# Causal attention of a twelve-stage network, rebuilt around turned scores and one reciprocal a batch

## The chip, the cores and the metric

The program runs on one core of a Trainium2 chip. The metric is device time in microseconds (us) from the start of the execution to its end; lower is better. The engines are TensorE (PE, with its weight loads shown apart as PEld), VectorE (DVE), ScalarE (ACT), GpSimd (POOL) and SyncE (SP, which here only issues DMAs).

## The reference, cut to what matters

The network has twelve stages over x, 4096 tokens of 128 numbers, seen here as 8 batches (`NB`) of 512 tokens (`T`). The change touches one stage, the fifth, causal attention with 16 heads, keys of 8 numbers and values of 64, on the normalised x, with the residual added:

```python
def _layernorm(x, axis=-1, eps=1e-05):
    m = jnp.mean(x, axis=axis, keepdims=True)
    v = jnp.var(x, axis=axis, keepdims=True)
    return (x - m) / jnp.sqrt(v + eps)

def _L1_attn_ref(x, Wq, Wk, Wv, Wo):
    HEADS, D_MODEL, D_V = (16, 128, 64)
    D_K = D_MODEL // HEADS
    ...
    scores = jnp.einsum('bhqd,bhkd->bhqk', q, k) / scale
    causal = jnp.triu(jnp.ones((T, T), dtype=bool), k=1)
    scores = jnp.where(causal, jnp.asarray(-jnp.inf, scores.dtype), scores)
    attn = jax.nn.softmax(scores, axis=-1)
    ctx = jnp.einsum('bhqk,bhkd->bhqd', attn, v)
    out = ctx.transpose(0, 2, 1, 3).reshape(B, T, HEADS * D_V)
    return out @ Wo
```

## The kernel before, in words

`stage_L1_attn` runs two stages one after the other; between stages all engines meet at a barrier. The first, `prep`, normalises x, transposes it and writes the transposed x to HBM (`XNT`). The second, `attention(kind="causal")`, walks 8 batches. A batch is 64 units: 4 tiles of 128 queries times 16 heads, tile by tile. A unit of tile `it` sees `(it + 1) * 128` keys (`width`), so a row of queries costs 128, 256, 384 or 512 keys.

What a unit does, and on which engine: TensorE multiplies a head's queries by the keys twice (`kA` and `kB`, bf16 pieces of the keys, L1031 and L1032), queries on the partitions. VectorE adds the mask and takes the row minimum of the negated scores in one pass (L1288). ScalarE takes the exponential and the row sum (L1194). TensorE transposes the probabilities 128 by 128 (L1052), VectorE copies them out of PSUM to `pT` (L1298), and TensorE multiplies: a 128x128 piece of `pT` is the stationary operand, 64 value columns stream past it (L1079). Scores of unit u, transposes of u-3 and values of u-5 stand next to each other in TensorE's order. After each tile VectorE inverts the 16 row sums (L1313) and scales the tile (L1315), TensorE transposes it (L1107), VectorE copies it (L1327) and TensorE multiplies by `wo` (L1115). The projections of the next batch stand between units 12 and 60. GpSimd cuts queries and keys of the next batch into bf16 pieces (L836 to L846).

In the traces an fp32 product is two records; one of bf16, and an fp32 transpose, is one. The lists of instructions below name the tensors `a_9_...`; the profile drops the number.

A sibling is already in the program, `heads_attention` (stage 11, rows named L1636 to L1838). It has no mask, values of 8 numbers, and works in slots: scores of slot n+7 (for the maxima only), turned scores of slot n (keys on the partitions), values of slot n-2. Its heads lie at partitions 0, 32, 64 and 96, so that products of several heads run side by side.

Of the kernel before, what the change touches and what calls it, by code (L numbers as in the profile page):

```python
# [683 lines left out]
def attention(nc, name, W, kind, xnt, S, X, out):  # L684

    key = {"rel": "A0", "block": "A1", "causal": "A2", "plain": "A3"}[kind]
    DV = 64 if kind == "causal" else HD  # L690
    VW = HEADS * DV
    NV = TILES * VW // 512 if kind == "causal" else TILES
    QK = 8
    block_kind = kind == "block"
    added = kind in ("rel", "causal")
    U = TILES * 4 if block_kind else TILES * HEADS
    PERT = U // TILES
    OB = 2 if kind == "causal" else 1
    OT = VW // 128
    projected = kind != "rel"  # L700
    TURN, VALUES = 3, 5
    late = VALUES - 3 + (0 if kind == "causal" else 2)


    ahead = not block_kind

    split = kind in ("plain", "causal")
    BUF = 2 if ahead else 1  # L710
    between = [u for u in range(12, U) if (u - 12) % 16 < 9][:QK + NV] if ahead else []
    with Stage(nc, name) as st:
        ident = st.sb("ident", [128, 128])
        wq = st.sb("wq", [128, 4, 128])
        wk = st.sb("wk", [128, 4, 128])
        bq = st.sb("bq", [128, 4])
        bk = st.sb("bk", [128, 4])
        wv = st.sb("wv", [128, VW])
        xT = st.sb("xT", [128, 2, T])
        xt = st.sb("xt", [128, 2, TILES, D])  # L720
        q = st.sb("q", [128, BUF, 4, 4, T], BF16 if split else F32)
        if split:
            kA = st.sb("kA", [128, BUF, 4, T], BF16)
            kB = st.sb("kB", [128, BUF, 4, T], BF16)
            staged = st.sb("staged", [128, 8, T])
            whole = st.sb("whole", [128, 4, T], BF16)
            taken = st.sb("taken", [128, 8, T], BF16)
            bias_n = st.sb("bias_n", [128, 8])
            scale_n = st.sb("scale_n", [128, 1])

            rest = st.sb("rest", [128, 2, T])
            second = st.sb("second", [128, 2, T], BF16)
            keys_split = st.sem("keys_split")
            dve_step = st.sem("dve_step")
            slots = st.sb("slots", [128, 5])
            staged_done = st.sem("staged_done")
            split_done = st.sem("split_done")
            pool_step = st.sem("pool_step")
            bias_scaled = st.sem("bias_scaled")
        else:  # L740
            k_ = st.sb("k", [128, BUF, 4, T])
        wide = kind == "causal"
        if wide:
            va = st.sb("va", [128, BUF, TILES, VW])
        else:
            va = st.sb("va", [128, BUF, TILES, HEADS, 32])
            oU = st.sb("oU", [128, 2, T])
        p = st.sb("p", [128, 4, T])
        pT = st.sb("pT", [128, 3, T])
        nm = st.sb("nm", [128, 4, 4])  # L750
        rs = st.sb("rs", [128, TILES, HEADS])
        ri = st.sb("ri", [128, 2, HEADS])
        o = st.sb("o", [128, 2, VW])
        xo = st.sb("xo", [128, 2, TILES, D])
        psP = [st.ps(f"psP{i}") for i in range(2)]
        psS = [st.ps(f"psS{i}") for i in range(2)]
        psT = [st.ps(f"psT{i}") for i in range(2)]
        psO = [st.ps("psO", [128, 512 * OB])] if wide else [st.ps(f"psO{i}") for i in range(2)]
        if added:
            t = st.sb("t", [128, 4, T])  # L760
        if kind in ("causal", "block"):
            mask = st.sb("mask", [128, T])
        if block_kind:
            ident16 = st.sb("ident16", [128, 128], BF16)
            mask16 = st.sb("mask16", [128, T], BF16)
            mask_cast = st.sem("mask_cast")
        if kind == "rel":
            far = st.sb("far", [128, 2])
            kl = st.sb("kl", [128, BUF, 4, T // 2])
            kr = st.sb("kr", [128, BUF, 4, T // 2])  # L770
            pos = st.sb("pos", [128, TILES, 2, T])
        if kind != "causal":
            bv = st.sb("bv", [128, VW])
        if projected:
            wo = st.sb("wo", [128, OT, D])
            oT = st.sb("oT", [128, 2, VW])
            if kind != "causal":
                bo = st.sb("bo", [128, D])
        const_in = st.sem("const_in")
        x_in = [st.sem(f"x_in{s}") for s in range(2)]  # L780
        res_in = [st.sem(f"res_in{s}") for s in range(2)]
        in_free = st.sem("in_free")
        res_free = st.sem("res_free")
        proj_done = st.sem("proj_done")
        q_copied = st.sem("q_copied")
        qk_copied = st.sem("qk_copied")
        v_copied = st.sem("v_copied")
        scores_ready = st.sem("scores_ready")
        added_done = st.sem("added_done")
        max_done = st.sem("max_done")  # L790
# [60 lines left out]
        with nc.Block() as block:  # L851
            @block.sync
            def _(sp):
# [9 lines left out]
                if split:  # L863
                    const(slots[:], W["slots"])
# [4195 lines left out]
```

## Time and profile before

| | us |
|---|---|
| median of 3 runs | 5618.48 |
| lowest, highest | 5617.89, 5765.51 |
| the profiled execution | 5562.71 |
| its span in the trace | 5560.5 |
| mean granted TensorE clock | 0.786 |

The page's busy shares over the span are PE 70%, PEld 49%, DVE 50%, ACT 33%, POOL 36%, but they average over twelve stages with different limits. A granted clock of 1.00 in a stretch means 2.4 GHz throughout and 0.50 means 1.2 GHz throughout; values between are a mixture in time of the two.

### The profile page before, as it was taken

The numbers are of one execution on the slowest core, as the hardware profiler recorded it, in microseconds if no ns is written. First come the engines' busy times: TensorE is split into PE (matmuls) and PEld (weight loads), VectorE is DVE, ScalarE is ACT, GpSimd is POOL, SyncE is SP. The second block draws the span as 40 slices with busy tenths as digits, with TensorE's granted clock in tenths as the row PEclk, the third lists the DMA queues.
The fourth block names the chain that finished last, engine by engine and source line by source line (L and its number), as shares of the span: only waits on it lengthen the run. The fifth ranks groups of instructions, "written<-read, shape, count | busy, mean of one in ns | idle before, by whom it ended". The sixth has DMA issues, their size and how long they took to land. (4 is left out here: it accounts for less than half of the span.)

```text
span 5560.5 us, 86698 instructions
## 1 busy us (share of the span) xinstructions
PE 3882.8 (70%) x28466; PEld 2723.2 (49%) x28506; DVE 2796.4 (50%) x7339; ACT 1846.3 (33%) x3943; POOL 2024.0 (36%) x2114
## 2 busy tenths in 40 slices
PE   6819999997938355888888686528543763688756
PEld 4705666665826233777777554427222642122234
DVE  4424555554426345555555555425442652577571
ACT  1604444442712124444444221204110411366511
POOL 4842222213844356544444043544003433211114
PEclk9958999998969657988988788559765765799955
DMA  5447888883420221000000001242103333211134
GB/s 158 57 118 226 244 248 261 242 246 123 82 34 10 89 27 47 7 7 7 7 7 7 26 4 60 46 108 22 53 0 124 75 90 77 71 68 56 38 94 97
DMA packets 462952, 467.58 MB, mean 84 GB/s; under 512 B 46390, under 2 KB 429820, under 8 KB 461788
## 3 DMA queue, kind: packets, MB, share of 16 engines
q1 hardware_dynamic: 374076, 384.55, 22.7%
q0 software_dynamic: 83840, 69.21, 7.8%
q10 hardware_dynamic: 4608, 8.39, 0.4%
q8 instruction: 235, 3.85, 0.3%
q14 instruction: 193, 1.58, 0.1%
HBM read 265.01 MB, written 222.18 MB: 88 GB/s over the span
## 5 line engine op out<-in xcount | busy, mean ns | idle before, releaser
L1194 ACT ACTIVATE a_p<-a_t,a_nm 128x512 f32<-128x512 f32 (+3 forms) x512 | 290.5, 567 | 530.0 <-DVE a_nm L1288 529.4
L1079 PE MATMUL a_psO<-a_va,a_pT 128*128 128x64 f32 x2560 | 377.4, 283 | 66.4 <-DVE a_o L1315 66.4
L3808 DVE CUSTOM_DVE_ANT_0 a_t<-a_psR,a_pos 128x512 f32<-128x512 f32 x512 | 332.2, 686 | 168.3 <-DMA a_pos<-PR 59.8
L3701 ACT ACTIVATE a_pT<-a_psR 128x1024 f32<-128x1024 f32 x256 | 262.3, 1024 | 431.8 <-PE a_psR L3615 431.7
L1079 PEld LDWEIGHTS a_psO<-a_va,a_pT 128*128 128x128 f32 x2560 | 363.4, 211 | 71.9 <-DVE a_o L1315 53.3
L1288 DVE CUSTOM_DVE_ANT_0 a_t<-a_psS,a_mask 128x512 f32<-128x512 f32 (+3 forms) x512 | 250.4, 489 | 267.2 <-PE a_psS L1032 240.4
L1801 DVE TENSOR_REDUCE a_mx<-a_psR 128x2 f32<-128x1024 f32 x256 | 300.9, 1219 | 97.2 <-PE a_psR L1640 86.0
L1732 ACT ACTIVATE a_pT<-a_psR 128x1024 f32<-128x1024 f32 x256 | 261.1, 1025 | 217.8 <-PE a_psR L1658 214.4
L3609 PE MATMUL a_psR<-a_ident,a_t 128*128 128x128 f32 x2048 | 297.5, 291 | 9.1 <-ACT a_pT L3701 7.3
L1298 DVE COPY a_pT<-a_psT 128x512 f32<-128x512 f32 (+3 forms) x512 | 251.7, 492 | 81.9 <-PE a_psT L1052 11.0
L3609 PEld LDWEIGHTS a_psR<-a_ident,a_t 128*128 128x128 f32 x2048 | 233.5, 147 | 91.3 <-issue 47.3
L4004 POOL DMA_INDIRECT X<-m_ys,m_xi x156 | 249.6, 1600 | 72.2 <-issue 58.5
L4466 POOL DMA_INDIRECT X<-m_ys,m_xi x156 | 246.3, 1579 | 54.7 <-issue 45.3
L3501 POOL CAST a_mz<-a_mx 128x8 bf16<-128x8 f32 x64 | 14.0, 219 | 650.7 <-DVE a_mx L3808 596.5
L1052 PE MATMUL a_psT<-a_ident,a_p 128*128 128x128 f32 x1280 | 244.1, 291 | 2.4 <-ACT a_p L1194 0.8
L3817 DVE COPY a_rp<-a_psR 128x766 f32<-128x766 f32 (+1 forms) x128 | 113.7, 888 | 230.4 <-PE a_psR L3570 220.4
L4081 PE MATMUL m_psX<-m_ident,m_xs 128*128 128x128 f32 x156 | 54.5, 355 | 218.3 <-DMA m_xs<-XS 218.3
L320 PE MATMUL p_psY<-p_ident,p_y 128*128 128x128 f32 x128 | 35.7, 434 | 239.3 <-DVEq L259 239.3
L1052 PEld LDWEIGHTS a_psT<-a_ident,a_p 128*128 128x128 f32 x1280 | 176.1, 152 | 53.0 <-issue 8.1
L103 POOL DMA_DIRECT2D X<-a_xo x32 | 17.8, 557 | 461.7 <-DVE a_xo L1336 461.1
L2106 PE MATMUL a_psS<-a_prB,a_ident 128*128 128x256 f32 x512 | 141.0, 439 | 62.1 <-DVE a_prB L2265 62.1
L1031 PE MATMUL a_psS<-a_kA,a_q 128*128 128x128 bf16 (+3 forms) x472 | 150.2, 320 | 34.1 <-POOLq L942 17.7
(550 smaller groups left out, 10325.8 us busy)
## 6 DMA issues: line engine op xcount, KB each, us to landing
PR<-a_rp SPq DMA_DIRECT2D x96, 766.0 KB, 5.6
a_pos<-PR SPq DMA_DIRECT2D x64, 768.0 KB, 6.8
a_pos<-PR SPq DMA_DIRECT2D x64, 512.0 KB, 6.3
XS<-in_XS_fill_dram SPq DMA_DIRECT2D x8, 2574.0 KB, 12.6
m_xs<-XS SPq DMA_DIRECT2D x32, 528.0 KB, 5.5
PR<-a_rp SPq DMA_DIRECT2D x32, 510.0 KB, 5.1
r_wgu<-in_L_wgu_dram SPq DMA_DIRECT2D x64, 192.0 KB, 2.4
m_x<-X SPq DMA_DIRECT2D x16, 512.0 KB, 6.2
```

The costliest lines, as they stand in the source:

```text
L1052: ins = pe.transpose(psT[u % 2][:, j * 128:(j + 1) * 128], p[:, u % 4, j * 128:(j + 1) * 128], ident[:])
L1079: ins = pe.matmul(psO[0][:, h * DV:(h + 1) * DV], pT[:, u % 3, j * 128:(j + 1) * 128], va[:, qs, j, h * DV:(h + 1) * DV], start=(j == 0), ...
L1194: ins = a.activation(p[:, u % 4, 0:L], src[:, 0:L], ACT.Exp, bias=nm[:, u % 4, 0:1], scale=-1.0, accum_out=rs[:, it, h:h + 1])
L1288: v.tensor_tensor_reduce(out=t[:, u % 4, 0:L], in0=psS[u % 2][:, 0:L], in1=plus, scale=1.0, scalar=3e38, op0=ALU.add, op1=ALU.min, accum_o ...
L1298: v.tensor_copy(pT[:, u % 3, 0:width(it)], psT[u % 2][:, 0:width(it)]).then_inc(turned_copied, 1)
L1732: a_.activation(pT[:, n % PTB, 2 * pair:2 * pair + 2], psR[x % RING][:], ACT.Exp).then_inc(exp_done, 1)
L1801: v.tensor_reduce(mx[:, u // 4 % 2, u % 4, 2 * pair:2 * pair + 2], psR[x % RING][:], AX.X, ALU.max, negate=True).then_inc(max_done, 1)
L3609: pe.matmul(ps[:, e, j * 128:(j + 1) * 128], t[:, n % 4, 2 * pair + e, j * 128:(j + 1) * 128], ident[:], start=(j == 0), stop=False, is_tr ...
L3701: a_.activation(pT[:, n % PTB, 2 * pair:2 * pair + 2], psR[ring["T", n, pair] % RING][:], ACT.Exp).then_inc(exp_done, 1)
L3808: v.tensor_tensor_reduce(out=t[:, n % 4, g], in0=psR[ring["S", n, pair] % RING][:, e], in1=pos[:, it, g], scale=1.0, scalar=-3e38, op0=ALU ...
L4004: pool.indirect_dma_start(out=full, out_offset=bass.IndirectOffsetOnAxis(ap=xi[:, j:j + 1], axis=0), in_=ys[:, j], in_offset=None, compute ...
L4466: pool.indirect_dma_start(out=full, out_offset=bass.IndirectOffsetOnAxis(ap=xi[:, j:j + 1], axis=0), in_=ys[:, j], in_offset=None, compute ...
```

## The change

`causal_attention` takes the place of `prep` and `attention(kind="causal")`; all other stages stay. What it does:

- The normalisation moves into the stage. x is loaded once, normalised on VectorE (with GpSimd's power for the root), transposed on TensorE and never written to HBM.
- Queries and keys are cut into three bf16 parts each by four GpSimd instructions for all heads. SyncE lays the parts out in HBM (12 DMAs a batch) and brings them back (4 DMAs), so that one head has its products of parts in 48 partitions, two heads at partitions 0 and 64.
- A slot is two heads (`e` = 0, 1) and one step of keys: step 0 has 512 columns, step 1 has 384, step 2 has 256 and 128 together. A batch has 24 slots (8 pairs of heads by 3 steps), the stage 192.
- Masked scores are used for the maxima only: the mask enters by a product with the identity (L997, L1000), the maximum is VectorE's (L1226, L1228, L1229). GpSimd cuts the maxima into bf16 parts (L944 to L947); TensorE adds them to the queries as extra rows (L1079, L1081) and ScalarE copies the result (`qT`).
- Turned scores (L1028) are keys by queries with the maximum already subtracted, and unmasked. ScalarE's exponential writes `pT` from them directly; no transpose and no copy.
- In the diagonal blocks GpSimd then zeroes the later keys in place with `affine_select` (L934), 2x128 numbers a partition in steps 0 and 1, 4x128 in step 2.
- Values (L1051): the value columns, 64, are stationary, up to 512 columns of `pT` stream; the two heads lie in the two column halves. Sums of the probabilities come from products with a column of ones for two pairs at once (L1056), in every second pair.
- Once a batch VectorE inverts all 16 x 512 sums (L1237), a DMA writes them to HBM and four bring them back spread over the partitions (`spreadi`, 2 MB), and eight VectorE products scale the heads (L1243). Then four output products.

The core of the diff (removed lines left out, since the section on the kernel before prints them):

```diff
+def causal_attention(nc, name, W, X, SPREAD, INV):
+    LEAD, BEHIND = 7, 2
+    PAIRS, DV = HEADS // 2, 64
+    SLOTS = 3 * PAIRS
+    RING = 5
+    PTB = 7
+    STATS_AT, NORM_AT, SCALE_AT = 18, 21, 9
+    TASK = {(0, 0): ("n", 0), (1, 0): ("q", 0), (3, 0): ("k", 0)}
+    TASK.update({(i, 0): ("v", j) for j, i in enumerate((12, 13, 15, 16, 18, 19, 21, 22))})
+    TASK.update({(18 + k, 1): ("y", k) for k in range(TILES)})
...
+    def ring(n, what, e):
+        if n < 0:
+            return 2 * (n + LEAD) + e
+        if n < both:
+            return 2 * LEAD + 4 * n + (2 if what == "T" else 0) + e
...
+                def spread_inverse(b):
+                    if b >= 1:
+                        sp.wait_ge(inverse_in, 64 * b)
+                    sp.wait_ge(inverted, PIECES * (b + 1))
+                    sp.dma_start(INV, ri[0:128:8]).then_inc(inverse_out, 16)
...
+                def clear_later(n):
+                    c, buf = n % 3, n % PTB
+                    pool.wait_ge(exp_done, 2 * n + 2)
+                    if c < 2:
+                        dst, pattern = pT[:, buf, :, 0:128], [[0, 2], [1, 128]]
+                    else:
+                        dst = pT[:, buf].rearrange("p e (w k) -> p e w k", w=2)[:, :, :, 0:128]
+                        pattern = [[0, 2], [0, 2], [1, 128]]
+                    pool.affine_select(out=dst, in_=dst, pattern=pattern, base=0, channel_multiplier=-1,
+                                       compare_op=ALU.is_ge, fill=nothing).then_inc(masked, 1)
...
+                def values(n):
+                    b, m, c = n // SLOTS, n % SLOTS // 3, n % 3
+                    s, P, buf = b % 2, n // 3, n % PTB
+                    pe.wait_ge(masked, n + 1)
...
+                    for j in tiles:
+                        L = T - 128 * j
+                        for e in range(2):
+                            h = (2 * m + e) * DV
+                            ins = pe.matmul(psO[64 * e:64 * e + 64, 128 * j:T], va[:, s, j, h:h + DV],
+                                            pT[:, buf, e, at[j]:at[j] + L], start=(j == 0), stop=(j == 3))
+                    for j in tiles if m % 2 else ():
+                        L = T - 128 * j
+                        for g in range(4):
+                            ins = pe.matmul(psD[32 * g:32 * g + 32, 128 * j:T], ones[:, m // 2],
+                                            pT[:, (n - 3 if g < 2 else n) % PTB, g % 2, at[j]:at[j] + L],
+                                            start=(j == 0 and m == 1), stop=(j == 3 and m == PAIRS - 1), skip_group_check=True,
+                                            tile_position=(0, 32 * g))
...
+                for n in range(FIRST, LAST):
+                    if task(n, 0):
+                        misc(n, 0)
+                    if 0 <= n + LEAD < NS:
+                        scores(n)
+                    if 0 <= n < NS:
+                        turned(n)
+                    if 0 <= n - BEHIND < NS:
+                        values(n - BEHIND)
+                    if task(n, 1):
+                        misc(n, 1)
...
 def stage_L1_attn(nc, W, X, S):
-    prep(nc, "p3", W, X, S["XNT"])
-    attention(nc, "a2", W, "causal", S["XNT"], S, X, X)
+    causal_attention(nc, "a2", W, X, S["PAIRS"], S["INV"])
```

The order on TensorE before, in the third tile of a batch (`psS` scores, `psT` transposes, `psO` values, `psP` output): two units of one head each.

```order
L1031 MATMUL a_9_psS<-a_9_kA,a_9_q 128x384
L1032 MATMUL a_9_psS<-a_9_kB,a_9_q 128x384
L1052 MATMUL a_9_psT<-a_9_ident,a_9_p 128x128 x3
L1079 MATMUL a_9_psO<-a_9_va,a_9_pT 128x64 x3
L1107 MATMUL a_9_psP<-a_9_ident,a_9_o 128x128 x8
```

And now, in the second pair of heads, steps 0 and 1 of the values (`psR` scores and turned scores, `psD` sums, `mask` here is the bf16 mask):

```order
L997 MATMUL a_8_psR<-a_8_mask,a_8_ident 128x128 x2
L1008 MATMUL a_8_psR<-a_8_kA,a_8_qA 128x512 x2
L1028 MATMUL a_8_psR<-a_8_qT,a_8_kA 128x256 x2
L1028 MATMUL a_8_psR<-a_8_qT,a_8_kA 128x128 x2
L1051 MATMUL a_8_psO<-a_8_pT,a_8_va 64x512 x2
L1056 MATMUL a_8_psD<-a_8_pT,a_8_ones 32x512 x4
L997 MATMUL a_8_psR<-a_8_mask,a_8_ident 128x128 x2
L1008 MATMUL a_8_psR<-a_8_kA,a_8_qA 128x384 x2
L1028 MATMUL a_8_psR<-a_8_qT,a_8_kA 128x512 x2
L1051 MATMUL a_8_psO<-a_8_pT,a_8_va 64x384 x2
L1056 MATMUL a_8_psD<-a_8_pT,a_8_ones 32x384 x4
```

The transposes are gone, and what streams in the values is now up to 512 columns instead of 64.

The order on GpSimd before, while it cuts a quarter of the next batch's keys:

```order
L842 TENSOR_TENSOR a_9_kA<-a_9_staged,a_9_taken 128x512
L843 TENSOR_TENSOR a_9_rest<-a_9_staged,a_9_whole 128x512
...
L844 TENSOR_SCALAR a_9_second<-a_9_rest,a_9_slots 128x512
...
L845 TENSOR_SCALAR a_9_rest<-a_9_rest,a_9_slots 128x512
...
L846 TENSOR_TENSOR a_9_kB<-a_9_rest,a_9_second 128x512
```

And now, in slots 3 to 6 of a batch (`parts` are the bf16 parts of queries and keys, `mz` those of the maxima):

```order
L934 AFFINE_SELECT a_8_pT<-a_8_pT 128x2x128
L923 TENSOR_TENSOR a_8_parts<-a_8_rest,a_8_parts 128x512
L919 TENSOR_TENSOR a_8_rest<-a_8_whole,a_8_parts 128x512
L934 AFFINE_SELECT a_8_pT<-a_8_pT 128x2x128
L944 CAST a_8_mz<-a_8_mx 128x8
L945 TENSOR_TENSOR a_8_mr<-a_8_mx,a_8_mz 128x8
L946 CAST a_8_mz<-a_8_mr 128x8
L947 TENSOR_TENSOR a_8_mz<-a_8_mr,a_8_mz 128x8
L921 CAST a_8_parts<-a_8_rest 128x512
L934 AFFINE_SELECT a_8_pT<-a_8_pT 128x4x128
L923 TENSOR_TENSOR a_8_parts<-a_8_rest,a_8_parts 128x512
```

GpSimd did nothing between probabilities and values before; now each slot's values wait for its select, and the selects queue with the splitting of the next batch and of the maxima.

## Rows read from the trace of the kernel before

**Rows 1.** SyncE timeline: first row of the two replaced stages, then of the next

```profile
2071.92 0.34 SPq L180 DMA_DIRECT2D p_ident<-in_ident_dram  x1
...
3164.30 0.39 SPq L1977 DMA_DIRECT2D a_x<-X  x1
```

**Rows 2.** Busy time by stretch: two other attention stages (900, 4870), the causal stage (2171)

```profile
900.00:1000.00 100.00, 95.53 (x1225) 60.88 (x1228) 55.19 (x151) 46.88 (x60) 24.84 (x55) 0.97 0.85 252
...
2171.00:3150.00 979.00, 849.26 (x5783) 710.54 (x5821) 583.43 (x1687) 447.89 (x1218) 404.06 (x336) 0.89 0.02 6
4870.00:5250.00 380.00, 307.66 (x2751) 93.12 (x2749) 272.09 (x285) 230.54 (x245) 69.15 (x148) 1.00 0.16 53
```

**Rows 3.** TensorE products and weight loads of the old stage, by line

```profile
L1079 PE MATMUL a_psO<-a_va,a_pT 128*128 128x64 f32 x2560 | 377.4, 283 | 66.4 <-DVE a_o L1315 66.4
L1052 PE MATMUL a_psT<-a_ident,a_p 128*128 128x128 f32 x1280 | 244.1, 291 | 2.4 <-ACT a_p L1194 0.8
...
L1079 PEld LDWEIGHTS a_psO<-a_va,a_pT 128*128 128x128 f32 x2560 | 363.4, 211 | 71.9 <-DVE a_o L1315 53.3 <-issue 18.6
```

**Rows 4.** VectorE timeline, last tile of the old stage

```profile
3139.54 0.69 DVE L1298 COPY a_pT<-a_psT 128x512 f32<-128x512 f32 x1
...
3141.25 0.69 DVE L1298 COPY a_pT<-a_psT 128x512 f32<-128x512 f32 x1
```

**Rows 5.** TensorE timeline, last attention stage

```profile
5053.47 1.07 PE L1672 MATMUL a_psO<-a_pT,a_va 128*32 128x512 f32 x8
5054.47 0.40 PE L1690 MATMUL a_psX<-a_ident,a_mz 128*128 128x128 bf16 x4
...
5054.81 0.39 PE L1636 MATMUL a_psR<-a_kA,a_qA 32*128 32x512 bf16 x2
5055.03 0.38 PE L1658 MATMUL a_psR<-a_qB,a_kB 32*128 32x512 bf16 x2
```

**Rows 6.** TensorE timeline: projections of values, start of old stage

```profile
2144.16 6.69 PE L981 MATMUL a_psP<-a_wv,a_xT 128*128 128x512 f32 x14 [0.73 <-ACT a_taken L1162]
```

**Rows 7.** TensorE timeline: output product of one tile, causal stage

```profile
3097.53 2.05 PE L1115 MATMUL a_psP<-a_wo,a_oT 128*128 128x128 f32 x16 [0.52 <-DVE a_oT L1327]
```

**Rows 8.** TensorE timeline, end of the same stage: bank handed back by VectorE

```profile
5263.41 0.66 PE L1695 MATMUL a_psX<-a_ident,a_oU 128*128 128x128 f32 x4 [0.73 <-DVEq L1833]
```

**Rows 9.** VectorE by line and shape, whole program

```profile
L1801 DVE TENSOR_REDUCE a_mx<-a_psR 128x2 f32<-128x1024 f32 x256 | 300.9, 1219 | 97.2 <-PE a_psR L1640 86.0 <-DVE a_o L1830 1.8 <-POOL a_mz L1596 1.3
...
L2303 DVE TENSOR_TENSOR a_o<-a_psO,a_ri 128x512 f32<-128x512 f32 x16 | 11.1, 692 | 63.6 <-PE a_psO L2120 63.6
...
L2272 DVE TENSOR_REDUCE a_mx<-a_psS 128x64 f32<-128x512 f32 x16 | 11.0, 686 | 38.9 <-PE a_psS L2106 38.9
...
L2690 DVE RECIPROCAL sc_rinv<-sc_root 128x256 f32<-128x256 f32 x1 | 1.8, 1752 | 4.4 <-ACT sc_root L2669 4.4
```

**Rows 10.** VectorE timeline, start of old stage, GpSimd busy beside it

```profile
2153.32 0.68 DVE L843 TENSOR_TENSOR a_rest<-a_staged,a_whole 128x512 f32<-128x512 f32 x1
...
2159.67 1.63 DVE L843 TENSOR_TENSOR a_rest<-a_staged,a_whole 128x512 f32<-128x512 f32 x1
```

**Rows 11.** GpSimd by line and shape, whole program

```profile
L204 POOL TENSOR_TENSOR p_rstd<-p_vare,p_half 128x4 f32<-128x4 f32 x32 | 32.3, 1010 | 121.6 <-DVE p_vare L239 121.6
L2066 POOL TENSOR_TENSOR a_h<-a_zn,a_gb 128x512 f32<-128x512 f32 x16 | 28.8, 1802 | 1.3
...
L1581 POOL CAST a_parts<-a_whole 128x512 bf16<-128x512 f32 x16 | 9.8, 610 | 116.8 <-ACT a_whole L1742 116.8
L1596 POOL TENSOR_TENSOR a_mz<-a_mr,a_mz 128x16 bf16<-128x16 f32 x32 | 8.6, 268 | 2.6
```

**Rows 12.** SyncE timeline, start of the last attention stage

```profile
4713.17 0.34 SPq L1484 DMA_DIRECT2D a_ident<-in_ident_dram  x1
...
4762.70 0.32 SPq L1534 DMA_DIRECT2D a_qA<-SPREAD_q  x1
```

**Rows 13.** ScalarE timeline, same stage: its first exponential

```profile
4787.90 1.02 ACT L1732 ACTIVATE a_pT<-a_psR 128x1024 f32<-128x1024 f32 x1 [46.90 <-PE a_psR L1658]
```

More of the change, by code:

```diff
@@ L681, in _, with task, uses @@
                 pair(NB // 2 - 1, True)
[L684 to L711, printed above, removed]
+def causal_attention(nc, name, W, X, SPREAD, INV):
+    LEAD, BEHIND = 7, 2
+    PAIRS, DV = HEADS // 2, 64
+    SLOTS = 3 * PAIRS
+    NS = NB * SLOTS
+    RING = 5
+    PTB = 7
+    QROWS = 6 * HD
+    EPS = 1e-5
+    QS, KS = (0, 1, 2, 0, 1, 0), (3, 3, 3, 4, 4, 5)
+    STATS_AT, NORM_AT, SCALE_AT = 18, 21, 9
+    PIECES = 4
+    TASK = {(0, 0): ("n", 0), (1, 0): ("q", 0), (3, 0): ("k", 0)}
+    TASK.update({(i, 0): ("v", j) for j, i in enumerate((12, 13, 15, 16, 18, 19, 21, 22))})
+    TASK.update({(18 + k, 1): ("y", k) for k in range(TILES)})
+    def task(n, late):
+        i = n % SLOTS
+        b = n // SLOTS
+        if i % 3 == 2 and not late:
+            P = (n + 1) // 3
+            return ("m", P, 0) if 0 <= P < NB * PAIRS else None
+        if (i, late) not in TASK:
+            return None
+        kind, j = TASK[i, late]
+        c = b - 1 if kind == "y" else b + 1
+        return (kind, c, j) if 0 <= c < NB else None
+    FIRST, LAST = -SLOTS - 6, NS + 24
+    counted = [0]
+    for n in range(FIRST, LAST):
+        for late in range(2):
+            counted.append(counted[-1] + (task(n, late) is not None))
+    def uses(n, late=0):
+        return counted[2 * (n - FIRST) + late]
+    both = NS - LEAD
+    def ring(n, what, e):
[3 more added lines that the diff above has]
+            return 2 * LEAD + 4 * n + (2 if what == "T" else 0) + e
+        return 2 * LEAD + 4 * both + 2 * (n - both) + e
@@ L742, in attention @@
[L742 to L753, printed above, removed]
-        xo = st.sb("xo", [128, 2, TILES, D])
@@ L755, in attention @@
[L755 to L766, printed above, removed]
@@ L780, in attention @@
[L780 to L789, printed above, removed]
-        max_done = st.sem("max_done")
-        probs_done = st.sem("probs_done")
@@ new lines, in _, with lay @@
+                const(rows[:], W["pair_rows"])
+                const(wq[:], W["A2_wqc"])
+                const(wk[:], W["A2_wkc"])
+                const(mask[:].rearrange("p a b -> p (a b)"), W["A2_masks"])
+                const(wv[:].rearrange("p a b -> p (a b)"), W["A2_wv"])
+                const(wo[:], W["A2_wo"].rearrange("(c p) d -> p c d", p=128))
+                for b in range(1, 4):
+                    load_x(b)
+                def lay(name, s, slot):
+                    return SPREAD[name][s].rearrange("(e r c) (m t) -> r e (c m) t", e=2, c=HD, m=PAIRS)[slot]
@@ L946, in _, with link @@
-                for s in range(2):
-                    stored[s].wait(pool, 64 * (NB // 2))
+                pool.memset(half[:], -0.5).then_inc(pool_step, 1)
+                pool.memset(mz[:].rearrange("p a k e r -> p (a k e r)"), 0.0).then_inc(pool_step, 1)
+                pool.wait_ge(pool_step, 2)
+                steps = [2]
+                nothing = pool.to_reg(0.0)
+                def link(ins):
+                    steps[0] += 1
+                    ins.then_inc(pool_step, 1)
+                    pool.wait_ge(pool_step, steps[0])
@@ L1360, in _, with link @@
[L1360 to L1369 removed]
+                steps = [0]
+                def link(ins):
+                    steps[0] += 1
+                    ins.then_inc(dve_step, 1)
+                    v.wait_ge(dve_step, steps[0])
```

917 lines of the change are left out of this document (398 added, 519 removed).

## The prediction

> **What bounds the kernel now.** I first read where the replaced stages stand. SyncE's first rows give `prep` a start at 2071.9 and the stage after the causal one a start at 3164.3 [rows 1], so the part that changes takes 1092.4 us, and everything else, 4468 us, is untouched. Then the busy times inside the causal stage: TensorE 849 of 979 us, VectorE 583, ScalarE 448, GpSimd 404, at a granted clock of 0.89 [rows 2]. TensorE bounds it, but the reader should see with what: weight loads are busy 711 of those 979 us. The values alone are 2560 records with a 128-column weight load of 211 ns in front of each, for only 64 columns streamed, and 1280 transposes stand beside them [rows 3]. In the fourth tile VectorE takes the same time as TensorE: one copy of `pT` starts 1.71 us after the last, and copy and masked minimum are 0.69 us each [rows 4]. So both the transposes with their copies and the short values must go if the stage is to shorten, and the change removes both.
>
> **Price of TensorE's new work, a batch.** The sibling stage gives the rates at a clock of 1.00 [rows 2, 5]. Two bf16 products of 512 columns on different partition quarters start 0.22 us after the pair before, so 512 columns cost 0.213 us at 2.4 GHz and the two heads share it. Four fp32 products of 512 columns side by side take 1.00 us from their start to the next kind: four times 0.213 is 0.85, and about 0.15 is the change from one layout to another. The four 128-column products of the maxima take 0.33, again 0.12 over 0.213. For one pair of heads (three slots):
> bf16 columns: mask 1024 (not shared between the heads), scores 1280, turned 1280, maxima 1024, together 4608, or 1.92 us.
> fp32 columns: values 1280, sums 1280 in every second pair, so 640; 1920 at four times the price, or 3.20 us.
> Changes of layout: mask to scores, turned to values, values to the next, in each slot, the sums in half of them and the maxima once: about 11.5 at 0.12, or 1.4 us.
> That is 6.5 us a pair and 52 us a batch. Projections and output: the values' projection takes 6.69/7 = 0.96 us a product [rows 6] and there are 8, 7.7 us; queries and keys 2.1; the transposes of x 0.6 [rows 8]; an output product is 2.05 us with its tail, say 1.9 [rows 7], four of them 7.6. Sum 18. TensorE: 70 us a batch, where it was 979/8 = 122 before.
>
> **The other engines, a batch.** VectorE: a maximum of 512 columns costs 0.686 and one of 1024 costs 1.219 [rows 9], so 384 cost about 0.55, 256 about 0.42, 128 about 0.29; four of them for 16 heads are 31 us. The reciprocal of 256 columns is 1.75 [rows 9], half of that and a little is 0.95, four are 3.8. Eight scalings at 0.692 [rows 9] are 5.5. Statistics, normalising and the four additions about 4. Sum 44. ScalarE: 1024 columns cost 1.02 [rows 13], 16 heads with 512 + 384 + 384 columns about 25, and 28 copies at about 0.59 give 16; sum 41. Neither reaches 70.
>
> **GpSimd, where the trace shows no select.** Known work: cutting queries and keys takes 2 x (2 x 0.61 + 2 x 1.15) = 7 us, the maxima 8 x 1.0 (four instructions near 0.25), the root 1.0 [rows 11]; with gaps about 20 us. The selects add 24 instructions over 16 x 256 + 8 x 512 = 8192 numbers a partition. From below, a one-input cast runs at 1.2 ns a number; the dearest streaming row is 1802 ns for 512, or 3.5 [rows 11]. A price below nothing is excluded, since nothing is removed in exchange that the sum does not already count. So 10 to 29 us plus some 0.1 each; I take 3, near the dear end, because a select with a pattern does more than a cast: 27 us, GpSimd 47 in all. The farthest row, the power, takes 1010 ns for four numbers [rows 11] and belongs to a rival. Where the price is as taken, the select is hidden: values of slot n are issued after the scores and turned scores of two more slots and one slot of values, over 4 us after the exponential. What is queued behind a waiting select is the cutting of the maxima, which has four slots to spare, and of the next batch.
> A page bears on it: the Trainium skill, "GPSIMD Engine Reference", section "Elementwise — side-by-side cycle accounting", puts about 2.6 cycles at 1.2 GHz on a number with two inputs and about 1.8 on a tight loop with one. As an estimate the selects would be 12 to 18 us by that page, and the forecast the same; the cast above agrees with less than its 1.5 ns.
>
> **Waits that TensorE will have.** Each of the 4 output products hands its only bank (`psX`) back through VectorE, and the next task of the following slot waits for it; the sibling's same step shows 0.73 us idle [rows 8]: 3 us. Two reciprocals in a slot are 1.9 us on VectorE beside 1.3 of maxima while a slot without sums has about 2.5 us of TensorE's work: 1 us. The scaling reads two operands from SBUF; in the start of the old stage the same kind of instruction took 0.68 us in one place and 1.63 in another [rows 10], with GpSimd busy in the second. If all eight are so, VectorE has 7.6 us more, and 2 of them reach TensorE. The inverses leave in slot 3 and are needed in slot 9, some 15 us for two trips and 2 MB; 252 GB/s in the relative stage [rows 2] make 8 us of the bytes, so they arrive just in time: 1 us. The ring has five banks for four uses a slot, so turned scores wait for the maximum of the slot before; where a slot has no sums, VectorE's 1.4 us and its signals are as long as TensorE's work: 3 us. Sum 10, and a batch is 80 us.
>
> The rule on the shared port would make the scaling dear throughout: the Trainium skill, "GPSIMD Engine Reference", section "Key points", says that GpSimd contends with VectorE instructions that have two SBUF inputs. The rows show it (1.63 against 0.68), but a VectorE of 52 instead of 44 us is still below 70.
>
> **Start and end.** In the sibling the parts return from HBM starting 49.5 us after the stage's first row [rows 12] and the first exponential stands 74.7 us after it (4787.9 - 4713.2) [rows 12, 13]. Here the normalisation comes first (some 5 us), but constants are fewer and the lead of 7 slots costs about 1.2 us a slot instead of 2.4; I take 60. The end: two slots of values 3, sums out and four reciprocals 5, two trips and 2 MB 13, eight scalings 6, four output products at half clock with their handing back 16, store 2, barrier 7: 52. The first batch has no outputs and the last no projections of a next one, 20 less. The new stage: 60 + 8 x 80 - 20 + 52 = 732 us. It saves 1092 - 732 = **360 us**, and a span of 5560.5 becomes 5200. The profiled execution itself took 5562.7, the median of the runs 5618.5, 56 more; I take the saving over as it is: **5258 us**.
>
> **Rivals.**
> TensorE waits more. In the sibling it is busy 308 of 380 us, 81% [rows 2], because two products wait for ScalarE in each slot. The same share here makes a batch 70/0.81 = 86, and 90 with the 10 us of waits partly counted again: 5310 to 5340. For it: single banks, many small hand-overs. Against: five banks instead of three and half the columns a bank.
> The clock stays as before. At 0.89 [rows 2] the 70 us become 79 and the batch 89: 5330. Against it: the stage whose TensorE is fed as evenly as this one will be has 1.00 at 81% busy [rows 2]. The Trainium skill, "TensorE: Matmul & The Clock Gate", section "Part 4: PE-mode transpose", states that transposes do not count as busy for the clock; by that rule leaving 1280 of them out raises it. The relative stage, full of such transposes, had 0.97 [rows 2], so the rule does not hold in this trace and I give it no gain.
> GpSimd becomes the bound. Then each batch is 20 + 8192 numbers at the select's price; from 7.3 ns on it exceeds 80. At 10 ns it is 102 us a batch: 5430.
> The other side: the select runs like the power, element by element in software (1010 ns for four numbers [rows 11]). The change loses 2% once a batch takes 80 + (360 + 112)/8 = 139 us, that is from 14.5 ns a number; at 20 it is 184 us and the program 6090. Place: TensorE's wait for `masked` ahead of each slot's values. Against it: every GpSimd row that streams is at 3.5 or less.
> Better than forecast: waits all covered, 70 a batch and a shorter start: 5170.
>
> **How the numbers follow.** Forecast as worked out (5210 to 5300) 0.52; waits like the sibling 0.15; lower clock 0.12; GpSimd the bound 0.1, half of it under 5400; better 0.07; slower 0.03; that it is no change beyond 2% (5506 and up), 0.01. 2% is about what a measurement of this kernel can tell from no change. The range 5180 to 5400 holds the forecast, the two rivals near 5330, half of GpSimd's and a little of the better one, about 0.86. Faster by over 2%: 0.95; within: 0.02; slower: 0.03.
>
> **What would show it.** The stage's first and last SyncE rows 700 to 760 us apart; output products every 75 to 86 us a batch; TensorE busy near 85% at a clock near 1; L934 near 0.8 us for 2x128 and 1.5 for 4x128; L1051 waiting for GpSimd hardly at all; L1243 between 0.7 and 1.6. The forecast fails if L934 is above 2 us on the mean, if the clock falls under 0.9, or if turned scores wait for VectorE or ScalarE in most slots.

## The result and the profile after

| | before | after |
|---|---|---|
| median of 10 runs each | 5612.49 us | 5401.4 us (5362.1 to 5470.94) |
| the profiled execution, its span | 5562.71, 5560.5 us | 5388.23, 5386.6 us |
| first row of the replaced part to the next stage | 1092.4 us [rows 1] | 882.1 us |
| the rest of the span | 4468.1 us | 4504.5 us |

The ratio is 0.9623, 95% interval 0.9577 to 0.9669: faster, by 211 us and not by the forecast 360. 5258 was the forecast, and 5401 is one microsecond above the end of its range. Medians are over all executions, ratios over those outside a slower state at a lower granted clock that some executions of every kernel fall into, so two medians need not divide to the ratio.

SyncE's timeline of the changed kernel answers to [rows 1]. The stage saves 210 us; the untouched stages took 36 us more in this execution. Nothing in the change explains that: the profiled execution of the kernel before, 5562.71, lies below all ten of its runs, and in the other traces of the experiments the untouched stages take 4497 to 4650 us. The medians differ by 211, as the stage does.

```profile
2102.47 0.37 SPq L819 DMA_DIRECT2D a_xt<-X  x1
...
2984.60 0.39 SPq L1876 DMA_DIRECT2D a_x<-X  x1
```

Once a batch SyncE sends out the inverses, so these rows of the same timeline give the pace (start, duration, instruction). The distance is 102.2 us, where 80 was forecast. Between them lies what SyncE does for a batch: six DMAs of 128 KB lay the queries' parts out and hold it for 17.43 us, six more for the keys hold it for 16.30.

```profile
2481.42 0.54 SPq L869 DMA_DIRECT2D INV<-a_ri  x1
2483.29 2.61 SPq L877 DMA_DIRECT2D a_spreadi<-INV  x4
2486.00 17.43 SPq L845 DMA_DIRECT2D PAIRS_cq<-a_parts  x6
2503.47 16.30 SPq L845 DMA_DIRECT2D PAIRS_ck<-a_parts  x6
2528.08 0.80 SPq L857 DMA_DIRECT2D a_qA<-PAIRS_cq  x2
2528.91 0.89 SPq L857 DMA_DIRECT2D a_kA<-PAIRS_ck  x2
...
2583.61 0.53 SPq L869 DMA_DIRECT2D INV<-a_ri  x1
```

TensorE's timeline of the same batch shows who pays. It reaches the first scores of the next batch at 2514.3 us, and the keys are not there: in brackets, 25.22 us idle, ended by the DMA that brings `kA`. The values right behind the wait take 1.97 us for four products that took 1.08 elsewhere in the stage.

```profile
2514.03 0.28 PE L997 MATMUL a_psR<-a_mask,a_ident 128*128 128x128 bf16 x2
2539.52 0.61 PE L1008 MATMUL a_psR<-a_kA,a_qA 64*128 64x512 bf16 x2 [25.22 <-DMA a_kA<-PAIRS_ck]
...
2540.38 1.97 PE L1051 MATMUL a_psO<-a_pT,a_va 128*64 128x512 f32 x4
```

The waits between 2200 and 2900 us (line, what it waited for, us in total, times, longest) say that it is this wait in each of seven batches, and that GpSimd's select hardly makes TensorE wait.

```profile
PE a_psR L1008 <- DMA a_kA<-PAIRS_ck: 167.0, 7, 25.7
...
DVE a_oU L1243 <- DMA a_spreadi<-INV: 17.6, 6, 3.4
...
PEld a_psO L1051 <- POOL a_pT L934: 4.4, 12, 0.4
```

Busy time by stretch answers to [rows 2]; its columns are the stretch, its length, the busy times of PE, PEld, DVE, ACT and POOL, the granted clock, the DMA share and GB/s. The first row is six batches, the second a stretch of the lay-out, the third the wait, the fourth what follows.

```profile
2240.00:2870.00 630.00, 446.81 (x3415) 193.45 (x3445) 241.08 (x569) 235.64 (x470) 169.89 (x398) 0.86 0.25 56
2500.00:2514.00 14.00, 13.84 (x107) 5.65 (x107) 8.45 (x20) 8.37 (x17) 3.63 (x9) 1.00 0.14 50
2515.00:2539.00 24.00, 0.00 (x0) 0.00 (x0) 0.00 (x0) 0.00 (x0) 0.64 (x3) 0.54 0.43 91
2541.00:2580.00 39.00, 36.70 (x274) 17.95 (x274) 15.10 (x43) 16.06 (x32) 9.87 (x25) 0.96 0.05 14
```

Where it is fed, TensorE is busy 99% and 94% at a clock of 1.00 and 0.96; the clock falls to 0.54 while it stands idle, and so the mean comes to 0.86. The second row has the cause in its last two columns: during this stretch of the lay-out the DMA engines are 14% busy and move 50 GB/s. (In the first 8.5 us of the same lay-out the 2 MB of the spread inverses still move beside it, so its share is not the lay-out's own.) The share is the mean over the core's 16 DMA engines. Two of 16 engines are 12.5%. What one lay-out DMA writes is `[e=2][64][512]`: its slowest dimension in HBM has size 2 (`e`, the head of the pair). The Trainium skill, "DMA: Bandwidth & Descriptors", section "Why a DMA increments its semaphore by 16 and not by 1", says that a DMA is spread over the largest number of engines, 16 at most, that divides the slowest dimension of both sides. By that rule it is two here, and the trace agrees with 0.14. The next section tests it.

The trace of before could have told this. In the last attention stage the same kind of lay-out has a slowest dimension of 4 (its four quarters of the partitions). This is the kernel before, same columns:

```profile
4748.00:4754.00 6.00, 0.00 (x0) 0.00 (x0) 0.00 (x0) 0.00 (x0) 0.00 (x0) 0.50 0.27 87
```

0.27 and 87 GB/s there, near 4 of 16, and 0.14 and 50 here, near 2 of 16. At 87 GB/s the 1.5 MB of a batch take 18 us, at 50 they take 31.

### The profile page after: what moved, and what is told of

It is laid out like the page before. It is cut to its first block and busy times, and to the rows that moved or that the text cites. A ratio compares the mean times of both kernels' runs of the same rounds, so it can differ in the third digit from the quotient of the medians.

```text
span 5386.6 us, 79011 instructions
## 1 busy us (share of the span) xinstructions
PE 3617.3 (67%) x27027; PEld 2267.5 (42%) x27066; DVE 2487.6 (46%) x6270; ACT 1680.8 (31%) x3293; POOL 1785.7 (33%) x2262
## 5 line engine op out<-in xcount | busy, mean ns | idle before, releaser
L1226 DVE TENSOR_REDUCE a_mx<-a_psR 128x1 f32<-128x512 f32 (+1 forms) x256 | 147.0, 616 | 366.5 <-PE a_psR L1008 365.7
L934 POOL TENSOR_SCALAR_AFFINE_SELECT a_pT<-a_pT 128x256 f32<-128x256 f32 (+1 forms) x192 | 103.2, 538 | 495.8 <-ACT a_pT L1113 494.5
L1113 ACT ACTIVATE a_pT<-a_psR 128x384 f32<-128x384 f32 (+1 forms) x384 | 181.1, 524 | 264.7 <-PE a_psR L1028 250.5
L1008 PE MATMUL a_psR<-a_kA,a_qA 64*128 64x512 bf16 (+3 forms) x512 | 70.0, 311 | 205.1 <-DMA a_kA<-PAIRS_ck 205.1
L1051 PE MATMUL a_psO<-a_pT,a_va 128*64 128x512 f32 (+3 forms) x1024 | 187.4, 466 | 0.5 <-ACT a_oU L1120 0.5
L4447 PE MATMUL m_psG<-m_bT,m_wg 128*128 128x128 f32 x1248 | 171.5, 281 | 1.8 <-issue 0.8
L3919 POOL DMA_INDIRECT XS<-m_rows,m_sloti x128 | 123.8, 967 | 126.2 <-DVE m_sloti L4141 45.9
L4447 PEld LDWEIGHTS m_psG<-m_bT,m_wg 128*128 128x128 f32 x1248 | 155.2, 196 | 5.2 <-issue 4.0
L4357 POOL DMA_INDIRECT XS<-m_rows,m_sloti x128 | 123.1, 962 | 102.7 <-DVE m_gt L4584 64.3
L1553 PE MATMUL a_psR<-a_qA,a_kA 32*128 32x512 bf16 x512 | 98.2, 388 | 87.2 <-ACT a_pT L1631 87.1
```

What stands on the lines that cost most here:

```text
L1051: ins = pe.matmul(psO[64 * e:64 * e + 64, 128 * j:T], va[:, s, j, h:h + DV], pT[:, buf, e, at[j]:at[j] + L], start=(j == 0), stop=(j == 3))
L1113: a_.activation(pT[:, n % PTB, e, 0:L], psR[x % RING][:, 0:L], ACT.Exp).then_inc(exp_done, 1)
L1226: ins = v.tensor_reduce(mx[:, P % 2, it, e:e + 1], psR[x % RING][:, 0:L], AX.X, ALU.max, negate=True)
L4447: ins = pe.matmul(psH[j % 2][:, c * 128:(c + 1) * 128], wg[:, j % 4, c * 128:(c + 1) * 128], bT[:, j % 2], start=True, stop=True)
```

## The experiments

Each ran on the same chip as runs of the kernel before; the ratio is to those. The first four rows share seven such runs that spread from 5567 to 5709 us, so that by the ratio alone these four verdicts are unclear. halves2 and halves3 are halves once more on two other chips, and both are clearly faster. The stage itself is steadier than the whole: 688.8, 688.3 and 687.9 us in the three.

| label | median us | ratio, 95% interval | us of the stage | us a batch |
|---|---|---|---|---|
| again | 5465.71 | 0.9765 [0.9641, 0.9889] | 879.6 | 102 |
| halves | 5197.71 | 0.9271 [0.9159, 0.9383] | 688.8 | 76.4 |
| skip | 5228.47 | 0.9333 [0.9219, 0.9448] | 718.4 | 74.8 |
| halves_noselect | 5211.5 | 0.9272 [0.9142, 0.9402] | 686.7 | 75.8 |
| halves2 | 5221.97 | 0.9314 [0.9243, 0.9385] | 688.3 | 76.1 |
| tokens | 5431.7 | 0.9634 [0.9565, 0.9702] | 912.7 | 105.7 |
| halves_maskpe | 5249.52 | 0.9358 [0.9308, 0.9409] | 724.3 | 80.3 |
| scale10 | 5197.07 | 0.9251 [0.9202, 0.93] | 696.3 | 77.8 |
| direct | 5280.84 | 0.9405 [0.9357, 0.9453] | 692.5 | 77.3 |
| direct10 | 5218.38 | 0.9324 [0.9271, 0.9377] | 686.4 | 76.8 |
| halves3 | 5202.46 | 0.9257 [0.9208, 0.9306] | 687.9 | 75.8 |

The stage is measured as in the result. The pace is the mean of the first six distances between the rows of `INV<-a_ri`. The trace of direct is of its longest execution, 5343.78 us.

**again**, the changed kernel once more, as the measure for its neighbours.

> The changed kernel once more, on the chip of the next three, as their measure. Both theories: about 0.962 of the kernel before, near 5400 us, a batch of 102 us with 25 us in which TensorE waits for the parts of the keys.

Its stage took 879.6 us against 882.1.

**halves**, the lay-out on more engines. The two halves of a lay-out DMA are issued apart, so each has a slowest dimension of 64. Rows of 1 KB and all bytes stay as they are. (The counts that wait for `laid` double with the DMAs, here and in tokens.)

```diff
-sp.dma_start(lay(name, s, slot), parts[:, part]).then_inc(laid[s], 16)
+for e in range(2):
+    sp.dma_start(lay(name, s, slot)[e], parts[64 * e:64 * e + 64, part]).then_inc(laid[s], 16)
...
```

> Each of the 12 lay-out DMAs of a batch is cut into two, one for each of the two 64-partition halves, so that the slowest dimension on both sides is 64 and not 2. Same bytes, same rows of 1 KB. Theory A (the lay-out is slow because a slowest dimension of 2 puts it on 2 of the 16 DMA engines: share 0.14, 50 GB/s): SyncE is held for some 11 us a batch instead of 34, the parts are back before they are needed, the batch falls from 102 to 77-80 us, the start by some 20 us; about 5205 us. Theory B (the small rows written across HBM are slow in themselves): no change, 5400 us. Theory C (the parts are cut too late on GpSimd and the return trip is what is waited for): under 30 us less.

SyncE's timeline of halves shows twice the DMAs in less than half the time, 7.62 and 8.24 us for 17.43 and 16.30:

```profile
2390.92 0.50 SPq L870 DMA_DIRECT2D INV<-a_ri  x1
2392.75 2.62 SPq L878 DMA_DIRECT2D a_spreadi<-INV  x4
2395.47 7.62 SPq L846 DMA_DIRECT2D PAIRS_cq<-a_parts  x12
2403.12 8.24 SPq L846 DMA_DIRECT2D PAIRS_ck<-a_parts  x12
2412.89 0.79 SPq L858 DMA_DIRECT2D a_qA<-PAIRS_cq  x2
```

And by stretch, seven batches and a piece of the lay-out:

```profile
2200.00:2740.00 540.00, 500.80 (x3969) 221.16 (x3998) 275.38 (x644) 272.68 (x546) 192.30 (x458) 0.99 0.33 70
2392.00:2406.00 14.00, 12.52 (x114) 4.66 (x113) 6.35 (x14) 7.82 (x16) 6.86 (x18) 1.00 0.90 196
```

The 0.90 and 196 GB/s are not the lay-out's own: the second row of SyncE above brings back 2 MB of inverses in the same stretch. Batch 1 is laid out before there are inverses, so it can be compared alone. First the changed kernel, then halves:

```profile
2198.00:2223.00 25.00, 24.68 (x207) 9.30 (x209) 11.39 (x26) 14.00 (x30) 10.63 (x30) 1.00 0.14 47
```

```profile
2178.00:2193.00 15.00, 14.84 (x131) 5.39 (x129) 7.61 (x18) 8.37 (x18) 8.49 (x23) 1.00 0.40 95
```

The share goes from 0.14 to 0.40 and the rate from 47 to 95 GB/s. 0.40 is more than six of 16 engines can give; that all 16 take part is not shown by it. SyncE now issues 64 KB every 0.66 us, which is 99 GB/s, so the estimate from these rows is that issuing sets the pace. The wait for `kA` falls from 167.0 us in 700 to 5.5 in 540:

```profile
PE a_psR L1009 <- DMA a_kA<-PAIRS_ck: 5.5, 5, 2.4
```

TensorE is busy 93% at a clock of 0.99. Theory A, few DMA engines in the lay-out, is borne out; B (no change) and C (under 30 us) fall. One changed line and its counts are worth 191 us of the stage.

**skip** leaves out the lay-out and the return from the third batch on; the scores are computed from the parts that the first two batches left.

```diff
 def lay_out_parts(b):
     if b >= 2:
-        sp.wait_ge(spread[s], 64 * (b // 2))
+        return
 def bring_parts(b):
     if b >= 2:
-        sp.wait_ge(turned_ready[0], SLOTS * (b - 1))
-        sp.wait_ge(turned_ready[1], SLOTS * (b - 1))
+        return
...
```

> The parts of batches 0 and 1 are laid out and brought back as before; from batch 2 on neither is done and the old parts are used (the scores of batches 2 to 7 are those of batches 0 and 1). All engines' other work is the same. It shows the batch without the trip: A, B and C alike 77 us a batch and six waits of 25 us gone, 5250 us. If the batch stays above 90, the wait only hid something else and A falls with it.

Two rows of SyncE's timeline, with nothing of the parts between them:

```profile
2488.20 0.53 SPq L868 DMA_DIRECT2D INV<-a_ri  x1
...
2563.12 0.51 SPq L868 DMA_DIRECT2D INV<-a_ri  x1
```

74.9 us is what a batch costs without the trip. The changed kernel had 102.2, of which 25.2 were the wait itself, 77.0 left: so some 2 us a batch more went with the wait, the products that ran slow right behind it being a part. The split leaves 1.5 us of the trip's price. The stage of skip is still 30 us longer than that of halves, because its first two batches are laid out the slow way: its first `INV<-a_ri` comes 174.6 us after the stage's first row, that of halves after 138.0.

**halves_noselect** takes the select out: later keys stay in the probabilities of the diagonal blocks.

```diff
-if 0 <= n < NS:
-    clear_later(n)
...
-pe.wait_ge(masked, n + 1)
+pe.wait_ge(exp_done, 2 * n + 2)
```

> As halves, and GpSimd's select is left out: the values wait for the exponential alone, so later keys in the diagonal blocks are not zeroed. If the select is hidden, as the prediction had it, within 10 us of halves. If GpSimd is in the chain of the values once the trip is gone (the rival), 50 us or more below halves.

686.7 us of the stage against 688.8, and medians 14 us apart the other way with overlapping intervals: the select is off the path, as the prediction had it.

**tokens** is the control for the split. The number of DMAs and their bytes are those of halves; the cut goes through the 512 tokens, so the slowest dimension stays 2. It has a side effect: each contiguous row in HBM is 512 bytes instead of 1 KB.

```diff
+for i in range(2):
+    t = slice(i * T // 2, (i + 1) * T // 2)
+    sp.dma_start(lay(name, s, slot)[:, :, t], parts[:, part, t]).then_inc(laid[s], 16)
...
```

> The changed kernel with each of the 12 lay-out DMAs of a batch split in two as well, but along the 512 tokens: the same number of DMAs and the same bytes in each as in the split that helped, and the slowest dimension on the HBM side stays 2. Theory A (the number of DMA engines follows from the slowest dimension, 2): the DMA share during the lay-out stays near 0.14, SyncE is held as long as in the changed kernel or longer (33 us or more a batch for 24 DMAs), TensorE waits 25 us or more for a_kA in each batch, ratio 0.965 to 0.985 to the kernel before. Rival D (a DMA of 128 KB is too large for a queue's ring, and smaller ones pass quicker, whatever their dimensions): 16 us a batch on SyncE, batches of 75 to 79 us, ratio 0.925 to 0.935.

> The kernel with each of the 12 lay-out DMAs of a batch split by its slow dimension, once more, as the measure for the runs beside it. Expected: 0.925 to 0.935 of the kernel before, 75 to 79 us a batch.

SyncE's timeline of tokens:

```profile
2526.41 0.53 SPq L871 DMA_DIRECT2D INV<-a_ri  x1
...
2531.00 22.31 SPq L847 DMA_DIRECT2D PAIRS_cq<-a_parts  x12
2553.35 18.60 SPq L847 DMA_DIRECT2D PAIRS_ck<-a_parts  x12
...
2631.78 0.54 SPq L871 DMA_DIRECT2D INV<-a_ri  x1
```

And a stretch of its lay-out:

```profile
2550.00:2570.00 20.00, 8.83 (x75) 3.83 (x72) 6.51 (x15) 6.71 (x14) 4.79 (x12) 0.80 0.15 45
```

24 DMAs of 64 KB now take 40.9 us instead of 15.9, at a share of 0.15, and TensorE waits for `kA` 133.0 us in 450, up to 28.7 at a time. Rival D, the size of a DMA, falls; the dimension decides. The shorter rows may be why tokens is slower still than the changed kernel (912.7 us against 882.1), which no run separates; they are not why halves is faster, since there they are 1 KB as before. The ratios of tokens and halves2, same chip, are 0.9634 and 0.9314.

**halves_maskpe** asks what the part of the change in its name is worth: the mask goes back to TensorE, the select away.

```diff
+pe.matmul(ps[e][:, 0:128], ident16[:], mask16[:, 1, 0], start=True, stop=False, skip_group_check=True)
...
-                start=(j != 3), stop=True, skip_group_check=True)
+                start=False, stop=True, skip_group_check=True)
...
-pe.wait_ge(masked, n + 1)
+pe.wait_ge(exp_done, 2 * n + 2)
```

> The split of the lay-out, and the mask put back where the changed kernel took it from: no select on GpSimd; in each slot TensorE adds the bf16 mask to both heads' turned scores by products with the identity (128 columns a head in steps 0 and 1, 256 in step 2), and the values wait for the exponential alone. Same output. Theory E (unmasked turned scores with GpSimd's select are worth the columns that TensorE doesn't stream): 4 x 0.21 us columns in bf16 plus the changes of layout, 1.0 to 1.3 us a pair, 8 to 10 us a batch, so the stage is 60 to 80 us longer than with the split alone, 5260 to 5290, ratio near 0.94. Rival F (TensorE has that much slack in each slot, since it waits for the ring and the banks): under 15 us, ratio as the split's.

Busy time in the same stretch as that of halves above:

```profile
2200.00:2740.00 540.00, 521.17 (x4048) 228.97 (x4087) 261.01 (x614) 259.92 (x517) 102.25 (x273) 1.00 0.32 69
```

TensorE is busy 521 of 540 us instead of 501, and a batch takes 80.3 us instead of 76.4. The stage is 36 us longer, about half of the expected 60 to 80, and the medians 28 us apart with overlapping intervals. Three executions of the split agree on the stage within 1 us, so the 36 are clear of noise and rival F, under 15, falls. Theory E is right in kind and double in size: leaving the mask to the select is worth 4 us a batch. TensorE's busy time rose by 521/540 x 80.3 - 501/540 x 76.4 = 7 us a batch, near the 8 to 10 expected; 3 of the 7 went into waits that it had anyway.

**scale10** lets VectorE scale the heads one slot later.

```diff
-STATS_AT, NORM_AT, SCALE_AT = 18, 21, 9
+STATS_AT, NORM_AT, SCALE_AT = 18, 21, 10
```

> The split of the lay-out, with the first scaling of the heads one slot later (SCALE_AT 10 for 9), so that VectorE does not stand 2.8 us in slot 9 of a batch for the spread inverses while two banks of scores wait for their maxima. If that wait reaches TensorE (its row shows 2.6 us at most behind a maximum): 1 to 2 us a batch, 8 to 16 us in all, ratio 0.002 to 0.003 below the split's. If the banks cover it: no difference that can be measured.

The wait for VectorE's maximum went from 14.0 us in 450 (halves2) to 1.7, but the one for `kA` rose from 5.1 to 18.3, and the pace from 76.1 to 77.8. The ratio 0.9251 is not apart from 0.9314. The stage of its one trace is 8 us longer. So no gain was measured; but neither case of the expectation came, since the banks did not cover the wait: it moved to the keys.

**direct and direct10** leave HBM out: parts go from SBUF to SBUF.

```diff
-sp.dma_start(lay(name, s, slot)[e], parts[64 * e:64 * e + 64, part]).then_inc(laid[s], 16)
+r = 64 * e + HD * slot
+sp.dma_start(dst[r:r + HD, s], parts[64 * e:64 * e + 64, part]).then_inc(spread[s], 16)
...
```

`bring_parts` and its four DMAs are gone; direct10 has `SCALE_AT` 10 as well.

> On top of the split: no trip through HBM for the parts. Each of the 24 DMAs of a batch (64 KB, 64 partitions) writes straight into the 8 partitions of qA or kA where its part belongs; the four DMAs that bring the parts back are gone. By theory A each has a slowest dimension of 8 in SBUF, so half of the DMA engines (share up to 0.5), 64 KB in well under the 0.63 us that SyncE takes for one: SyncE 15 to 17 us a batch as with the split, no trip of 9 to 13 us behind it. In the batches the last wait for a_kA (0.5 to 2.4 us) goes, 1 us a batch; the start of the stage is 8 to 14 us shorter. Together 10 to 25 us less than the split, ratio 0.922 to 0.930. Rival: writes of 8 partitions at a time from 64 are slow in SBUF (SyncE 30 us or more a batch, a wait of TensorE for a_kA again, batches of 85 us or more, 5280 and up).

> The same, with the first scaling of the heads one slot later as in scale10. There TensorE waited up to 4.7 us for a_kA instead of up to 2.6 for a maximum, so the gain of the one went into the other; with the parts there in time neither is left. Expected: 74 to 75.5 us a batch, 5 to 15 us less than the direct one, ratio 0.919 to 0.928. If the pace is set by TensorE's work alone: same as the direct one.

> The split alone, as the measure for the two beside it: 0.927 to 0.932 of the kernel before.

The wait of direct10 in 450 us, and then the stretch in which its copies of batch 1 move alone:

```profile
PE a_psR L998 <- DMA a_kA<-a_parts: 19.4, 5, 7.0
```

```profile
2187.00:2202.00 15.00, 15.00 (x131) 5.30 (x132) 8.03 (x18) 8.70 (x18) 8.85 (x23) 1.00 0.53 72
```

Both expectations missed. direct is 1.5% slower than halves3 (intervals apart), direct10 about even with it (overlapping), and its stage of 686.4 us is that of halves3. The keys still arrive up to 7 us late although one trip is gone. The share of 0.53 is near 8 of 16 engines, as the expectation took from the slowest dimension of 8. But they move only 72 GB/s at it, where halves moves 95 at 0.40. SyncE is free after 16 to 18 us, while 1.5 MB at 72 GB/s take 22, so the copies end after their issue; that is an estimate, and why each busy engine moves less here is open. What direct loses is not seen in its stage: the 692.5 us of its trace are 4.5 more than halves3 has, and that execution reached the stage 122 us later than halves3 did, through stages that the edit does not touch. So the 78 us between the medians of direct and halves3 have no cause shown, and direct10, the same copies, does not have them.

halves is the version to keep: 0.9257 to 0.9314 of the kernel before in three measurements, 179 to 204 us below the median of the change as it was made.

## Why the prediction was wrong

**The step that failed** is the price of a batch, 80 us, and in it the way of the parts. The prediction counts 12 lay-out DMAs and 4 return DMAs in its description of the change and then gives them no term in the batch: it lists hand-backs, reciprocals, scalings, inverses and the ring as TensorE's waits, and of the DMAs prices only the inverses. From SyncE's rows: lay-out from 2486.0, return from 2528.1, first product with the new keys at 2539.5, together 53.5 us; TensorE was ready for them at 2514.3, after 28.3. The difference is the 25.2 us of the bracket. The term that it put at nothing is thus 25 us in each of seven batches, where 1.5 us a batch are left once the lay-out is split. The numbers for it were at hand: the sibling's lay-out stood in the trace of before with a share of 0.27 at a slowest dimension of 4, and this one has 2.

**The sum with the measured terms.** Forecast: start 60, middle 640 - 20, end 52, in all 732. Measured: the first turned scores (L1028) stand at 2186.6, 84 us after the stage's first row; the last at 2938.2, 751.6 later; the end takes 46. The start is 24 over, and 18 of it are the same cause: lay-out and return lie in it once uncovered (27 us of SyncE, where halves has 15), and the start of halves is 66.0. The other 6 were mis-sized. The middle is 132 over, the end 6 under. 732 + 24 + 132 - 6 = 882. The saving of 1092 - 732 = 360 became 210. 5258 + 150 = 5408 is 7 us over the median measured, because the ten runs of the kernel before have a median 6 us below the three that the forecast started from.

Halves splits the 132: its middle is 577.5 us, 42 under the forecast, and the changed kernel's is 174 over that. So the lay-out cost 18 + 174 = 192 us, and other terms of the batch that were too dear gave 42 back. That the time came so near the end of the range is partly luck.

**What held.** With the fault mended, the terms can be read against halves, as shares of its 540 us at 76.4 us a batch: TensorE 70.9 (70 taken), VectorE 39 (44), ScalarE 38.6 (41), GpSimd 27 (47), waits of TensorE 5.5 (10 taken). Its stage of 688.8 is 43 below the forecast. So what bounds the stage and the sum of TensorE's work were right, and waits and GpSimd too dear. Whether each price in that sum (bf16 columns, fp32 columns, a change of layout) is right by itself is not shown.

**The select.** GpSimd by line and shape, changed kernel, answers to [rows 11]:

```profile
L934 POOL TENSOR_SCALAR_AFFINE_SELECT a_pT<-a_pT 128x256 f32<-128x256 f32 x128 | 59.0, 461 | 264.9 <-ACT a_pT L1113 264.3
L934 POOL TENSOR_SCALAR_AFFINE_SELECT a_pT<-a_pT 128x512 f32<-128x512 f32 x64 | 44.2, 691 | 230.8 <-ACT a_pT L1113 230.2
```

461 ns for 256 numbers and 691 for 512 are 0.9 ns a number and 0.23 us to start, 12.9 us a batch where I took 27. I had leant on the dear end of [rows 11]; the cast, 1.2 ns, was the near row. The estimate that the prediction worked out from the Trainium skill, "GPSIMD Engine Reference", section "Elementwise — side-by-side cycle accounting", was 12 to 18 us, and the total measured lies in it. It does so partly by chance: that estimate was 1.5 to 2.2 ns a number and nothing for the start, and the trace has 0.9 ns a number, 7.4 us, and 24 starts, 5.5 us.

**VectorE**, changed kernel, by line and shape, answers to [rows 9, 10]:

```profile
L1226 DVE TENSOR_REDUCE a_mx<-a_psR 128x1 f32<-128x512 f32 x128 | 82.3, 685 | 278.1 <-PE a_psR L1008 277.2
...
L1243 DVE TENSOR_TENSOR a_oU<-a_oU,a_spreadi 128x512 f32<-128x512 f32 x64 | 45.0, 712 | 34.4 <-DMA a_spreadi<-INV 34.4
L1237 DVE RECIPROCAL a_ri<-a_sums 128x128 f32<-128x128 f32 x32 | 27.9, 917 | 7.9 <-ACT a_sums L1124 7.9
```

The maximum is as taken, the reciprocal 0.92 for 0.95, and the scaling 0.71: the dear case of [rows 10], 1.63, did not come. GpSimd was in fact busy beside both rows of [rows 10], so that alone does not separate them. What the new stage shows is a give and take between the scaling and the select, here both ways:

```profile
2499.11 0.64 POOL L934 TENSOR_SCALAR_AFFINE_SELECT a_pT<-a_pT 128x512 f32<-128x512 f32 x1
2499.32 0.96 DVE L1243 TENSOR_TENSOR a_oU<-a_oU,a_spreadi 128x512 f32<-128x512 f32 x1
...
2508.76 0.68 DVE L1243 TENSOR_TENSOR a_oU<-a_oU,a_spreadi 128x512 f32<-128x512 f32 x1
2508.82 1.11 POOL L934 TENSOR_SCALAR_AFFINE_SELECT a_pT<-a_pT 128x512 f32<-128x512 f32 x1 [0.93 <-ACT a_pT L1113]
```

The one that starts second is drawn out. A scaling that began while a select ran took 0.95 or 0.96 us, once in each of seven batches; most others took 0.68, and the selects that began within them took up to 0.97 instead of 0.41, or 1.11 instead of 0.64. The inverses were late by 2.9 us a batch at VectorE (17.6 in 6), where I had 1.

**The rivals.** "TensorE waits more" came true neither by its time (5310 to 5340 named, 5401 come) nor by its place: not ScalarE or the banks in each slot, but one DMA a batch. "The clock stays as before" would have read the 0.86 as a cause; it follows from the wait, since halves has 0.99. The 0.97 of [rows 2] that the prediction holds against the rule on transposes does not settle that question: in those 100 us other products stand beside the transposes, which are busy for 34.6. GpSimd as the bound, and the slower case, fell with the select's 0.54 us on the mean. Of the signs that the prediction names, the pace (102 for 75 to 86), the busy share (71% for 85%) and the clock (0.86 for 1, and under 0.9, which it names as failure) all pointed at the fault. L1051's wait for the select was as small as forecast, the scaling lay at the low end, and the select was cheaper than named (0.46 and 0.69 for 0.8 and 1.5).

## What to carry to other kernels

Price every DMA of a stage by its share of the 16 engines, read in a stretch where nothing else moves, and ask of each access pattern what size its slowest dimension has: a small one, such as a leading "2 heads", turned 16 us of lay-out into 34, and issuing it as separate DMAs brought that back. For a trip that recurs, add up issue, landing, return and landing, and set it against the time until its first reader; a description of the order of work is no price. An engine whose clock falls may only be waiting: look for the longest bracket first.

## What was not expected of the hardware

- A DMA of 128 KB with a slowest dimension of 2 held SyncE for 2.8 us (16.87 us for six on the mean), one of 64 KB with 64 for 0.66 us (7.6 to 8.2 us for twelve), one of 64 KB with 2 again for 1.7 (40.9 for 24). So SyncE's own time is lost as well as the transfer's.
- Copies from SBUF to SBUF into 8 partitions each saved one of two trips and yet no time (up to 7.0 us of waiting for `kA`); alone they moved 72 GB/s at a share of 0.53.
- A select on GpSimd and a product of VectorE with two inputs in SBUF get in each other's way, and the one that starts second is drawn out (select 0.64 to 1.11 us, scaling 0.68 to 0.96).
